# Causal attention units: dividing the probabilities before they are turned, in place of scaling the value product

## The chip, the cores and the metric

The kernel runs on one core of a Trainium2 chip. The metric is device time in microseconds (us) of one execution. TensorE is called PE here, its weight loads PEld, VectorE DVE, ScalarE ACT, GpSimd POOL and SyncE SP, as in the profile.

## The reference, cut to what matters

Two attention layers (the first with a sliding window of 128 and sinks, the second causal) and a mixture of experts run over x of 2 x 512 x 256. The change touches the causal layer alone:

```python
def attention(h, wq, wk, wv, wo):            # 32 heads of 64, 8 key and value heads
    ...
    scores = jnp.where(causal, scores, jnp.finfo(scores.dtype).min)
    attn = jax.nn.softmax(scores, axis=-1)
    out = jnp.einsum('bhqk,bhkd->bhqd', attn, v)
    out = out.transpose(0, 2, 1, 3).reshape(b, s, NH * D)
    return out @ wo
```

A softmax row is exp(score - max) divided by the row's sum. The division can be made on the probabilities (128 queries x as many keys as there are) or later, on the product with v.

## The kernel before

The attention work is cut into 128 units. A unit is one key and value head (four query heads) of one tile of 128 queries. Units 0 to 63 belong to the windowed layer, units 64 to 127 to the causal one (`windowed(u)`). A causal unit has `u % 4 + 1` key tiles of 128 keys, so four units in a row have 1, 2, 3 and 4 key tiles; this text calls u % 4 the phase of a unit or step.

Every engine runs its own program, written by hand, as a loop over steps u; step u of an engine works on several units at once. Nothing reorders an engine's instructions: one that waits for a semaphore holds up all that stands behind it. The stages of a causal unit u are:

- PE, step u: `scores` (L1036), four heads, into two banks psS. DVE: `mask_max` (L1714) moves each head to the buffer `probs(u, j)` and takes its maximum. ACT: `exp_head` (L1335) takes the exponential in place and sums it.
- PE, step u+2: `turn_probs(u, k)` (L1046) transposes key tile k of the four heads into psX. `turn_probs(u, 0)` is the second thing that PE does in its step, behind the scores of head 0 of unit u+2; the other key tiles follow later in the step. ACT `probs_hi` and DVE `probs_lo` (L1736) split the result in a high and a low part, and PE `values` (L1069) multiplies by v into psO.
- The division: DVE `denominator` (L1731) takes the reciprocal of the sums, `rden`, in its step u+2. POOL `spread` (L797) writes it out over 256 columns, PE `turn_scale` (L1052, step u+3) transposes that with two matmuls into psO, ACT `scale_of` copies it out as rS, and DVE `scale_out` (L1742) multiplies the value product by it into oS.
- ACT `out_hi` rounds oS to oh, POOL `out_low` (L790) takes the rest, ol, and PE `out_project` (L1085, step u+5) multiplies both by the output weights.

Beside the units, a step can have an item of the projections of later units (`ahead(u)`, L968, L981, L998, L1010): query and key items take six matmuls of 512 columns, value items six of 256.

The order on POOL and on ACT is this. The last instruction of ACT's step u is `out_hi(u - 4)`, behind the fourth exponential of unit u. POOL's step u begins with `out_low(u - 4)`, which waits for just that (`a_oh`); then come weight splits (`low_weights`, L749, L754, L759, in 33 of the steps 65 to 127), in a few steps also the residual (L803, L804) or pieces of a table (L809 to L820), and then `spread(u - 1)`:

```python
def step(u):
    seg, r = divmod(u, SEGU)
    if 0 <= u - 4 < NU:
        out_low(u - 4)
    ...
    if u < NU:
        low_weights(u)
    ...
    if 0 <= u - 1 < NU:
        spread(u - 1)
```

Of the kernel before, what the change touches and what calls it, by code (L numbers as in the profile page):

```python
# [26 lines left out]
ALU = mybir.AluOpType  # L27
ACT = mybir.ActivationFunctionType

P = 128  # L30
# [6 lines left out]
NKV, QM = 8, 4  # L37
# [19 lines left out]
SEGU = NKV * TB  # L57
NU = 4 * SEGU
# [5 lines left out]
def windowed(u):  # L64
    return u < 2 * SEGU
# [85 lines left out]
def build(nc, x, w_attn, wo_attn, b_attn, outb, sinks, w_ffn, wo_ffn, ln1, ln2, gate, w_moe,  # L151
# [4 lines left out]
    with ctx:  # L156
# [9 lines left out]
        def sem(name):  # L166
            return ctx.enter_context(nc.semaphore(name))
# [42 lines left out]
        rden = sb_att("rden", [P, 4, QM])  # L210
# [19 lines left out]
        oS = sb_att("oS", [P, 2, 2 * P])  # L230
# [14 lines left out]
        def probs(u, j):  # L245
            n = keys(u) * P
            at = PROB[u % TB] + j * n
            return pbuf[:, at:at + n]
# [63 lines left out]
        psO = bank("psO")  # L312
# [57 lines left out]
        v_rden = sem("v_rden")  # L370
        v_pl = sem("v_pl")
        v_os = sem("v_os")
# [14 lines left out]
        a_exp = sem("a_exp")  # L387
# [17 lines left out]
        g_pl = sem("g_pl")  # L405
        g_ol = sem("g_ol")
        g_rx = sem("g_rx")
        s_mod = sem("s_mod")
        s_trig = sem("s_trig")
        s_pj = sem("s_pj")  # L410
# [31 lines left out]
        def wait(eng, signal, value):  # L442
            if value > 0:
                eng.wait_ge(signal, value)

        def apart(eng):
            eng.nop(nofuse=True)
# [274 lines left out]
        def _(pool):  # L722
            G = nc.gpsimd
# [68 lines left out]
            def spread(u):  # L792

                pool.wait_ge(v_rden, u + 1)
                wait(pool, s_rx, u)
                apart(pool)
                G.tensor_copy(rdenx[:, :].rearrange("p (h d) -> p h d", h=QM),  # L797
                              rden[:, u % 4, :].unsqueeze(2).broadcast_to([P, QM, HD])).then_inc(g_rx, 1)

            def residual(t):  # L800
                pool.wait_ge(v_ye, t + 1)
                apart(pool)
                link(G.tensor_tensor(yN[:, t, :], yN[:, t, :], GA[:, t // TB, :], ALU.mult))  # L803
                G.tensor_tensor(xN[:, t, :], xN[:, t, :], yN[:, t, :], ALU.add).then_inc(g_x, 1)  # L804
# [17 lines left out]
# [4 lines that stand above are left out]
                if seg == 2 and 8 <= r < 20:  # L826
                    tables(r - 8)
                if seg in (1, 2) and 3 <= r < 3 + TB:
                    residual(TB * (seg - 1) + r - 3)
                if turns(u - 1):  # L830
                    rope_low(ahead(u - 1)[:2])
                if u < NU:
                    low_weights(u)
                if turns(u):
                    rope_sum(ahead(u)[:2])
                if 0 <= u - 1 < NU:
                    spread(u - 1)
                if u == SEGU - 1:
                    rows = yg.rearrange("(t p) d -> p t d", p=P)
                    first, end = (MAXT + 2) * 7 // 8, MAXT + 2  # L840
                    pool.dma_start(rows[:, first:end, :], sq[:, :].unsqueeze(1).broadcast_to([P, end - first, D]))\
                        .then_inc(st_y, 16)
                if seg in (0, 2) and 20 <= r < 25:
                    gate_rows(GA if seg == 0 else GB, r - 20)
# [87 lines left out]
        def _(pe):  # L932
# [106 lines left out]

            def turn_probs(u, k):  # L1040
                kt = KT[u] + k + 1
                if k == 0:
                    pe.wait_ge(a_exp, QM * (u + 1))
                wait(pe, v_pl, kt - 2)
                for j in range(QM):
                    last = turn(psX[kt % 2][:, j * P:(j + 1) * P], probs(u, j)[:, k * P:(k + 1) * P], idn[:, :])  # L1046
                last.then_inc(s_X, 1)
# [64 lines left out]
            def step_causal(u):  # L1112
                now = u < NU
                nk = keys(u - 2) if u - 2 < NU else 0
                if now:
                    scores(u, 0)
                if nk > 0:
                    turn_probs(u - 2, 0)
                if now:
                    scores(u, 1)  # L1120
                if u == 2 * SEGU:
                    values(u - 3, 0)
                if u - 3 < NU:
                    values(u - 3, keys(u - 3) - 1)
                if now:
                    scores(u, 2)
                if u - 3 < NU:
                    turn_scale(u - 3)
                if nk > 1:
                    turn_probs(u - 2, 1)  # L1130
                if now:
                    scores(u, 3)
                if now and ahead(u):
                    project(ahead(u))
                if nk > 2:
                    turn_probs(u - 2, 2)
                if nk > 1:
                    values(u - 2, 0)
                if nk > 2:
                    values(u - 2, 1)  # L1140
                if nk > 3:
                    turn_probs(u - 2, 3)
                out_project(u - 5)
                if nk > 3:
                    values(u - 2, 2)
# [156 lines left out]
        def _(act):  # L1302
# [35 lines left out]
            def sink_exp(u):  # L1338
                act.wait_ge(v_es, u + 1)
                wait(act, v_den, u - 3)  # L1340
                nc.scalar.activation(esink[:, u % 4, :], esin[:, u % 4, :], ACT.Exp).then_inc(a_es, 1)
# [7 lines left out]
            def scale_of(u):  # L1349
                act.wait_ge(s_rx, u + 1)  # L1350
                wait(act, v_os, u - 1)
                copy(rS[:, u % 2, :], psO[:, 2 * P:4 * P]).then_inc(a_rx, 1)

            def out_hi(u):
                act.wait_ge(v_os, u + 1)
                wait(act, s_Y, u - 1)
                copy(oh[:, u % 2, :], oS[:, u % 2, :]).then_inc(a_oh, 1)
# [112 lines left out]
            def step_causal(u):  # L1470
                now = u < NU
                nk = keys(u - 2) if u - 2 < NU else 0
                if now:
                    high_weights(u)
                if nk > 0:
                    probs_hi(u - 2, 0)
                if now:
                    exp_head(u, 0)
                if u - 3 < NU:
                    scale_of(u - 3)  # L1480
                if now:
                    exp_head(u, 1)
                if u == 2 * SEGU:
                    sink_exp(u - 1)
                if nk > 1:
                    probs_hi(u - 2, 1)
                if now:
                    exp_head(u, 2)
                if nk > 2:
                    probs_hi(u - 2, 2)  # L1490
                if now and ahead(u):
                    high(ahead(u))
                if nk > 3:
                    probs_hi(u - 2, 3)
                if now:
                    exp_head(u, 3)
                if u - 4 < NU:
                    out_hi(u - 4)
                between(u)
# [131 lines left out]
        def _(dve):  # L1631
            V = nc.vector
# [84 lines left out]
            def sink_in(u):  # L1717
                dve.wait_ge(v_max, QM * (u + 1))
                wait(dve, a_es, u - 3)
                g = u // TB % NKV  # L1720
                V.tensor_tensor(esin[:, u % 4, :], sink_b[:, g * QM:(g + 1) * QM], nmax[:, u % 4, :], ALU.add).then_inc(v_es, 1)
# [16 lines left out]
            def scale_out(u):  # L1738
                dve.wait_ge(s_PV, KT[u + 1])
                wait(dve, g_ol, u - 1)  # L1740
                dve.wait_ge(a_rx, u + 1)
                V.tensor_tensor(oS[:, u % 2, :], psO[:, 0:2 * P], rS[:, u % 2, :], ALU.mult).then_inc(v_os, 1)  # L1742

# [75 lines left out]
            def step_causal(u):  # L1819
                now = u < NU  # L1820
                nk = keys(u - 2) if u - 2 < NU else 0
                if now and ahead(u - 1):
                    take(ahead(u - 1))
                if u - 3 < NU and keys(u - 3) > 3:
                    probs_lo(u - 3, 3)
                if now:
                    mask_max(u, 0)
                    mask_max(u, 1)
                if nk > 0:
                    probs_lo(u - 2, 0)  # L1830
                if u == 2 * SEGU:
                    sink_in(u - 1)
                if now:
                    mask_max(u, 2)
                if u - 3 < NU:
                    scale_out(u - 3)
                if u - 2 < NU:
                    denominator(u - 2)
                if nk > 1:
                    probs_lo(u - 2, 1)  # L1840
                if now:
                    mask_max(u, 3)
                if nk > 2:
                    probs_lo(u - 2, 2)
                between(u)
# [303 lines left out]
```

## Time and profile before

| what | value |
|---|---|
| median of three runs | 1084.35 us (1083.75 to 1085.33) |
| the profiled execution | 1083.23 us, span of its instructions 1081.7 us |
| PE, PEld busy | 966.4 us (89%), 904.5 us (84%) |
| DVE, ACT, POOL busy | 788.6 us, 751.7 us, 463.4 us |
| mean granted clock of PE | 0.951 of full speed |
| steps 65 to 127 | about 423 to 804 us of the span |

The share of busy time is an average over stages: the causal steps are the stretch from about 416 to 820 us of the span. In a row of the timeline the first number is the start, the second the time taken; `xN` merges N instructions alike.

### The profile page before, as it was taken

The page shows a single profiled execution, that of the slowest core. Times are in us where ns is not written, and L with a number is a line of the kernel's source. Part 1 is how long each engine was busy: PE and PEld are TensorE (multiplying, and loading weights), DVE is VectorE, ACT ScalarE, POOL GpSimd, SP SyncE. Part 2 cuts the span into 40 slices and gives each one's busy share as a digit, 9 for nine tenths or more (in the row PEclk, how much of TensorE's full clock was granted, in tenths as well). Part 3 has the DMA queues.
Part 4 walks back from the last instruction along what each step waited for, and adds up shares of the span by engine and source line. Part 5 has one row for each costly group of instructions (what it writes and reads, how often), then busy time and mean ns, then how long its engine had stood idle before and what let it go on. Part 6 is the DMA issues. An engine that isn't in the chain of part 4 may idle for free.

```text
span 1081.7 us, 22953 instructions
## 1 busy us (share of the span) xinstructions
PE 966.4 (89%) x6862; PEld 904.5 (84%) x6862; DVE 788.6 (73%) x2303; ACT 751.7 (69%) x2120; POOL 463.4 (43%) x548
## 2 busy tenths in 40 slices
PE   4759999999889899999999999999997489999991
PEld 2549888999779799988999999999986389999991
DVE  6639999889888777777776777777764746666646
ACT  2248878888778688788888788877885245565641
POOL 2246658868556443433354233222323733222243
PEclk8869999999999899999999999999998689999996
DMA  9668798787554686546456654544303265655323
GB/s 184 158 161 253 221 219 224 226 261 145 165 127 121 164 214 172 142 108 172 122 128 175 150 136 138 136 118 147 79 2 111 90 220 155 174 169 171 115 65 106
DMA packets 146574, 166.18 MB, mean 154 GB/s; under 512 B 79555, under 2 KB 101315, under 8 KB 141331
## 3 DMA queue, kind: packets, MB, share of 16 engines
q1 hardware_dynamic: 130131, 143.92, 51.1%
q0 software_dynamic: 3536, 10.82, 3.1%
q10 hardware_dynamic: 12784, 9.97, 2.9%
q8 instruction: 56, 0.92, 0.4%
q14 instruction: 67, 0.55, 0.2%
HBM read 105.88 MB, written 58.79 MB: 152 GB/s over the span
## 4 chain that ended last, share of the span: by engine, by line
PE 59%; DVE 17%; ACT 10%; issue 8%; DMA 2%; POOL 2%; SPq 1%; DVEq 1%; ACTq 0%; POOLq 0%
PE psO L1069 14%; PE psS L1036 10%; PE psX L1046 9%; PE psP L968 6%; PE psY L1085 6%; ACT wgt_hi L1303 3%; DVE pbuf L1714 3%; DVE gated L2033 2%; PE psO L1052 2%; PE psS L1221 2%; PE psX L1221 2%; PE psP L998 2%; DVE pTl L1736 2%; DVE den L1728 1%; PE psP L981 1%
## 5 line engine op out<-in xcount | busy, mean ns | idle before, releaser
L1335 ACT ACTIVATE pbuf<-pbuf,nmax 128x256 f32<-128x256 f32 (+3 forms) x512 | 263.9, 517 | 39.1 <-DVE nmax L1714 38.1
L1036 PE MATMUL psS<-kT,qE 128*128 128x256 f32 (+3 forms) x1024 | 239.1, 318 | 26.7 <-DVE nmax L1714 25.8
L1714 DVE CUSTOM_DVE_ANT_0 pbuf<-psS,mcau 128x256 f32<-128x256 f32 (+3 forms) x512 | 219.8, 434 | 49.4 <-PE psS L1036 44.0
L1736 DVE TENSOR_TENSOR pTl<-psX,pTh 128x512 fp32r<-128x512 f32 x272 | 186.8, 687 | 73.3 <-ACT pTh L1303 72.3
L1303 ACT ACTIVATE pTh<-psX 128x512 fp32r<-128x512 f32 x272 | 160.4, 590 | 57.9 <-PE psO L1069 40.3
L1036 PEld LDWEIGHTS psS<-kT,qE 128*128 128x128 f32 x1024 | 162.2, 194 | 39.0 <-DVE nmax L1714 34.0
L1069 PE MATMUL psO<-pTh,vpad 128*128 128x256 f32 x1088 | 186.9, 294 | 5.0 <-DVE oS L1742 3.2
L790 POOL TENSOR_TENSOR ol<-oS,oh 128x256 fp32r<-128x256 f32 x128 | 94.9, 741 | 200.1 <-ACT oh L1303 195.6
L1046 PE MATMUL psX<-idn,pbuf 128*128 128x128 f32 x1088 | 162.7, 275 | 8.4 <-ACT pbuf L1335 5.6
L1069 PEld LDWEIGHTS psO<-pTh,vpad 128*128 128x128 f32 x1088 | 149.7, 190 | 13.4 <-DVE oS L1742 6.9
L1046 PEld LDWEIGHTS psX<-idn,pbuf 128*128 128x128 f32 x1088 | 126.9, 142 | 15.0 <-ACT pbuf L1335 5.8
L797 POOL COPY rdenx<-rden 128x256 f32<-128x256 f32 x128 | 50.9, 398 | 162.8 <-DVE rden L1731 126.0
L1069 PE MATMUL psO<-pTl,vpad 128*128 128x256 f32 x544 | 109.2, 282 | 0.0
L1335 ACT ACTIVATION_READ_ACCUMULATOR pbuf<-pbuf,nmax 128x1 f32 x512 | 98.3, 192 | 0.0
L1069 PEld LDWEIGHTS psO<-pTl,vpad 128*128 128x128 f32 x544 | 83.8, 189 | 0.0
L1303 ACT ACTIVATE hTh<-gated 128x320 fp32r<-128x320 f32 x64 | 30.2, 471 | 69.8 <-DVE gated L2033 69.8
L1085 PE MATMUL psY<-woh,oh 128*128 128x256 f32 x256 | 75.2, 294 | 3.1 <-POOL ol L790 3.1
L1085 PE MATMUL psY<-wol,oh 128*128 128x256 f32 x256 | 72.6, 284 | 0.0
L1085 PE MATMUL psY<-woh,ol 128*128 128x256 f32 x256 | 72.6, 284 | 0.0
L891 POOL TENSOR_TENSOR wgt_lo<-mrawB,wgt_hi 128x768 fp32r<-128x768 f32 x14 | 25.7, 1836 | 95.7 <-ACT wgt_hi L1303 95.7
L1303 ACT ACTIVATE rS<-psO 128x256 f32<-128x256 f32 x128 | 48.3, 377 | 24.5 <-PE psO L1052 23.5
L1742 DVE TENSOR_TENSOR oS<-psO,rS 128x256 f32<-128x256 f32 x128 | 53.7, 419 | 13.2 <-ACT rS L1303 10.7
(290 smaller groups left out, 2366.9 us busy)
## 6 DMA issues: line engine op xcount, KB each, us to landing
qd<-st SPq DMA_DIRECT2D x32, 1024.0 KB, 4.5
qE<-qd SPq DMA_DIRECT2D x128, 256.0 KB, 5.9
mrawV<-in_w_moe SPq DMA_DIRECT2D x32, 384.0 KB, 3.5
mrawB<-in_w_moe SPq DMA_DIRECT2D x32, 384.0 KB, 3.4
kT<-kd SPq DMA_DIRECT2D x64, 128.0 KB, 4.2
kT<-kd SPq DMA_DIRECT2D x32, 256.0 KB, 4.2
kd<-st SPq DMA_DIRECT2D x7, 1024.0 KB, 4.8
xg<-sq ACTq DMA_DIRECT2D x7, 640.0 KB, 5.1
```

The source lines that it names most:

```text
L790: G.tensor_tensor(ol[:, u % 2, :], oS[:, u % 2, :], oh[:, u % 2, :], ALU.subtract).then_inc(g_ol, 1)
L797: G.tensor_copy(rdenx[:, :].rearrange("p (h d) -> p h d", h=QM), rden[:, u % 4, :].unsqueeze(2).broadcast_to([P, QM, HD])).then_inc(g_rx, 1)
L968: last = mm(ps[:, :], w[:, g % 2, k, i * P:(i + 1) * P], a[:, k, b * SEQ:(b + 1) * SEQ], start=(n == 1), stop=(n == 3 * KC))
L1036: last = mm(psS[j % 2][:, 0:n], qE[:, g % 2, j, t * P:(t + 1) * P], kT[:, g % 2, c, k0:k0 + n], start=(c == 0), stop=(c == 1))
L1046: last = turn(psX[kt % 2][:, j * P:(j + 1) * P], probs(u, j)[:, k * P:(k + 1) * P], idn[:, :])
L1069: last = mm(psO[:, 0:2 * P], vpad[:, quad % 2, c, kv, at:at + 2 * HD], pairs(pT)[:, r], start=(k == 0 and n == 0), stop=(k == keys(u) - 1 ...
L1085: last = mm(psY[t // 2][:, t % 2 * D:(t % 2 + 1) * D], a[:, u % 2, i * P:(i + 1) * P], w[:, g % 2, i * D:(i + 1) * D], start=(first and n ...
L1303: copy = lambda o, i: nc.scalar.activation(o, i, ACT.Copy)
L1335: nc.scalar.activation(pj, pj, ACT.Exp, bias=nmax[:, u % 4, j:j + 1], scale=-1.0, accum_out=sums[:, u % 4, j:j + 1]).then_inc(a_exp, 1)
L1714: V.tensor_tensor_reduce(probs(u, j), psS[j % 2][:, 0:n], mcau[:, SEQ - n:], -SCALE, 3e38, ALU.add, ALU.min, nmax[:, u % 4, j:j + 1]).then ...
L1736: V.tensor_tensor(pTl[:, kt % 2, :], psX[kt % 2][:, :], pTh[:, kt % 2, :], ALU.subtract).then_inc(v_pl, 1)
L1742: V.tensor_tensor(oS[:, u % 2, :], psO[:, 0:2 * P], rS[:, u % 2, :], ALU.mult).then_inc(v_os, 1)
```

## The change

For causal units the scaling of the value product goes: no `spread`, no `turn_scale`, no `scale_of`; `scale_out` becomes a plain copy of psO to oS. In place of it the probabilities are multiplied by the reciprocal where they lie, heads 0 to 2 by POOL (`share_heads`, three instructions of 128 x 128 to 128 x 512) and head 3 by ACT (`share_head`, one). The denominator moves one step earlier on DVE, from step u+2 to step u+1, between `probs_lo(u - 2, 0)` and the third `mask_max`. `turn_probs(u, 0)` now waits for both multiplications (`g_sc`, `a_sc`) and not for the exponentials alone. `share_heads(u - 1)` stands where `spread(u - 1)` stood in POOL's step u; `share_head(u - 1)` stands behind the second exponential of ACT's step u. Windowed units stay as they are.

```diff
+            def share_heads(u):
+
+                pool.wait_ge(v_rden, u + 1)
+                for j in range(QM - 1):
+                    apart(pool)
+                    last = G.tensor_scalar(probs(u, j), probs(u, j), rden[:, u % 4, j:j + 1], None, ALU.mult)
+                last.then_inc(g_sc, 1)
...
                 if 0 <= u - 1 < NU:
-                    spread(u - 1)
+                    if windowed(u - 1):
+                        spread(u - 1)
+                    else:
+                        share_heads(u - 1)
...
             def turn_probs(u, k):
                 kt = KT[u] + k + 1
-                if k == 0:
+                if k == 0 and windowed(u):
                     pe.wait_ge(a_exp, QM * (u + 1))
+                elif k == 0:
+                    pe.wait_ge(g_sc, u - 2 * SEGU + 1)
+                    pe.wait_ge(a_sc, u - 2 * SEGU + 1)
...
-                if u - 3 < NU:
+                if windowed(u - 3):
                     turn_scale(u - 3)
...
+            def share_head(u):
+
+                act.wait_ge(v_rden, u + 1)
+                act.wait_ge(a_exp, QM * (u + 1))
+                pj = probs(u, QM - 1)
+                nc.scalar.activation(pj, pj, ACT.Copy, scale=rden[:, u % 4, QM - 1:QM]).then_inc(a_sc, 1)
...
-                if u - 3 < NU:
+                if windowed(u - 3):
                     scale_of(u - 3)
...
+                if u > 2 * SEGU and u - 1 < NU:
+                    share_head(u - 1)
...
+                if not windowed(u):
+                    V.tensor_copy(oS[:, u % 2, :], psO[:, 0:2 * P]).then_inc(v_os, 1)
+                    return
...
+                if u == 2 * SEGU + 1:
+                    denominator(u - 2)
+                if u > 2 * SEGU and u - 1 < NU:
+                    denominator(u - 1)
                 if now:
                     mask_max(u, 2)
                 if u - 3 < NU:
                     scale_out(u - 3)
-                if u - 2 < NU:
+                if u == 2 * SEGU:
                     denominator(u - 2)
```

## Rows read from the trace of the kernel before

**Rows 1.** Windows: length, busy us (count) of PE, PEld, DVE, ACT, POOL; clock, DMA.

```profile
560.00:620.00 60.00, 59.85 (x450) 56.26 (x449) 42.59 (x130) 48.56 (x138) 23.04 (x29) 1.00 0.58 143
```

**Rows 2.** Waits from 420 to 805 us: engine, tile, releaser: total, times, longest.

```profile
POOL ol L790 <- ACT oh L1303: 155.8, 61, 4.3
POOL rdenx L797 <- DVE rden L1731: 94.7, 58, 4.5
...
PEld psO L1069 <- DVE oS L1742: 4.5, 8, 1.2
```

**Rows 3.** Timeline of PE: first transposes of steps 66, 96 to 99, 127; scale turn of step 95.

```profile
428.79 0.60 PE L1046 MATMUL psX<-idn,pbuf 128*128 128x128 f32 x4
...
614.14 0.38 PE L1052 MATMUL psO<-idn,rdenx 128*128 128x128 f32 x2
614.36 0.60 PE L1046 MATMUL psX<-idn,pbuf 128*128 128x128 f32 x4
...
617.29 0.62 PE L1046 MATMUL psX<-idn,pbuf 128*128 128x128 f32 x4
...
623.98 0.60 PE L1046 MATMUL psX<-idn,pbuf 128*128 128x128 f32 x4
...
632.00 0.60 PE L1046 MATMUL psX<-idn,pbuf 128*128 128x128 f32 x4
...
635.61 0.60 PE L1046 MATMUL psX<-idn,pbuf 128*128 128x128 f32 x4
...
804.13 0.60 PE L1046 MATMUL psX<-idn,pbuf 128*128 128x128 f32 x4
```

**Rows 4.** Timeline of ACT: the last instruction of step 95.

```profile
618.21 0.40 ACT L1303 ACTIVATE oh<-oS 128x256 fp32r<-128x256 f32 x1
```

**Rows 5.** Timeline of POOL: starts of steps 65, 95 to 98, 126.

```profile
428.74 0.73 POOL L790 TENSOR_TENSOR ol<-oS,oh 128x256 fp32r<-128x256 f32 x1 [1.83 <-ACT oh L1303]
...
618.76 0.74 POOL L790 TENSOR_TENSOR ol<-oS,oh 128x256 fp32r<-128x256 f32 x1 [2.60 <-ACT oh L1303]
...
624.48 0.74 POOL L790 TENSOR_TENSOR ol<-oS,oh 128x256 fp32r<-128x256 f32 x1 [2.96 <-ACT oh L1303]
625.18 1.29 POOL L749 TENSOR_TENSOR wql<-wqraw,wqh 128x512 fp32r<-128x512 f32 x1
...
631.95 0.74 POOL L790 TENSOR_TENSOR ol<-oS,oh 128x256 fp32r<-128x256 f32 x1 [4.34 <-ACT oh L1303]
...
636.95 0.74 POOL L790 TENSOR_TENSOR ol<-oS,oh 128x256 fp32r<-128x256 f32 x1 [1.09 <-ACT oh L1303]
...
805.83 0.74 POOL L790 TENSOR_TENSOR ol<-oS,oh 128x256 fp32r<-128x256 f32 x1 [1.09 <-ACT oh L1303]
```

**Rows 6.** Groups by line and shape, 420 to 805 us: count, busy us, mean ns, idle.

```profile
L797 POOL COPY rdenx<-rden 128x256 f32<-128x256 f32 x63 | 25.0, 397 | 94.7 <-DVE rden L1731 94.7
L759 POOL TENSOR_TENSOR wol<-woraw,woh 128x512 fp32r<-128x512 f32 x16 | 20.7, 1295 | 0.5 <-POOL sinT L813 0.5
...
L803 POOL TENSOR_TENSOR yN<-yN,modb 128x256 f32<-128x256 f32 x4 | 2.9, 736 | 0.0
...
L736 POOL TENSOR_SCALAR cB<-modb 128x512 f32<-128x512 f32 x1 | 1.9, 1943 | 0.0
...
L742 POOL TENSOR_SCALAR modb<-modb 128x512 f32<-128x512 f32 x1 | 1.5, 1494 | 0.0
...
L813 POOL TENSOR_SCALAR sinT<-sinT 128x128 f32<-128x128 f32 x1 | 0.5, 529 | 0.0
```

**Rows 7.** The same view for ACT.

```profile
L1303 ACT ACTIVATE rS<-psO 128x256 f32<-128x256 f32 x62 | 23.6, 380 | 16.2 <-PE psO L1052 15.6
```

**Rows 8.** Busy time and granted clock (PEclk) around two idle spells of PE.

```profile
289.60:293.20 3.60, 0.02 (x1) 0.02 (x1) 3.53 (x9) 0.63 (x3) 0.15 (x1) 1.00 0.29 74
293.20:297.20 4.00, 4.00 (x16) 3.52 (x17) 3.89 (x13) 3.44 (x14) 2.37 (x3) 0.60 0.00 0
...
60.00:64.00 4.00, 3.22 (x9) 2.67 (x10) 0.18 (x1) 0.00 (x0) 0.68 (x1) 0.50 0.53 205
```

More of the change, by code:

```diff
@@ L407, in build @@
         g_rx = sem("g_rx")
+        g_sc = sem("g_sc")
+        a_sc = sem("a_sc")
         s_mod = sem("s_mod")
```

## Prediction

> **What bounds the kernel now.** I read the windows first, to find the engine that has no slack in the causal steps: in 60 us of them PE is busy for 59.85 us at the full granted clock (2.4 GHz), while POOL is busy for 23.04 us [rows 1]. So what is taken from PE there shortens the kernel, as long as PE is not made to wait. The waits say the same from the other side [rows 2]: the largest wait of PE or its weight loads in 385 us is 4.5 us, and the large ones are POOL's, 155.8 us for ACT's oh and 94.7 us for the reciprocal. POOL looks like an engine with room. What matters is when it has that room, so I read the timelines of PE, ACT and POOL against each other over four steps [rows 3 to 5]. They show how late in its own step POOL runs. ACT ends step 95 with oh, which ends at 618.21 + 0.40 = 618.61 us [rows 4]; POOL's step 95 begins with `out_low` 0.15 us later, at 618.76 [rows 5]. By then PE has begun the first transposes of step 96, at 617.29 [rows 3]. POOL's step 95 begins 1.47 us after that. For the steps 96, 97 and 98 the same difference, POOL's start of the step less PE's first transposes of the next step, is 624.48 - 623.98 = 0.50, 631.95 - 632.00 = -0.05 and 636.95 - 635.61 = 1.34 us [rows 3, 5]. I took it for all 62 pairs, from the first (428.74 - 428.79) to the last (805.83 - 804.13): the sum is 36.2 us.
>
> In the kernel before this costs nothing: `spread(u - 1)`, behind `out_low(u - 4)` in POOL's step u, is read by PE in the middle of step u+2, more than a step later. In the changed kernel `share_heads(u - 1)` stands in the same place, and PE wants it for `turn_probs(u - 1, 0)`, the second thing in its step u+1. That is the transpose against which I measured: at the moment at which PE comes to the wait, POOL has mostly not even begun the step in which the multiplications stand last.
>
> **The chain that the change makes.** From step to step it closes into a ring. PE's transposes of step u let ACT and DVE work; PE's fourth scores, or its item and the values, release ACT's last exponentials and copies of step u; `out_hi(u - 4)` follows; POOL's `out_low(u - 4)` waits for it; then the weight splits, then the three multiplications; and only then PE may turn in step u+1. ACT and DVE do little in that time, since the next probabilities reach them through PE. So the new distance of two turns is the old one plus the terms below, and I sum those over the 64 waits that the change adds (units 64 to 127).
>
> 1. Lateness of POOL's step: 36.2 us for 62 pairs, so 37 us for 64.
> 2. `out_low` itself, now on the path: 624.48 to 625.18 is 0.70 us from its start to the next instruction's [rows 5], times 64 is 45 us.
> 3. What stands between it and the multiplications: a weight split in 33 of these steps, 1.29 us each (L749 [rows 5], L759 [rows 6]), 43 us; the residual's two instructions in four steps, 0.74 us each [rows 6], 6 us; table pieces in twelve steps, of which the largest tensor_scalar took 0.53 us [rows 6], about 5 us in all. Together 54 us.
> 4. The multiplications. POOL has no such instruction with a per-partition operand in the trace. The nearest are tensor_scalar with one operation and a constant, 0.529 us at 128 columns and 1.494 at 512 [rows 6]. On the line through both, 256 and 384 columns cost 0.85 and 1.17 us. A unit has three, and each width comes 16 times: 48 x (0.53 + 0.85 + 1.17 + 1.49) = 194 us. The ends: the nearest row below is POOL's copy at 256 columns, 0.397 us; in proportion to the columns that gives 48 x 1.99 = 96 us. The nearest above is the tensor_scalar with two operations, 1.943 us at 512 [rows 6], 1.30 times as long: 252 us. I take 194, by the rows that have the same operation, one constant in place of one operand.
> 5. The signal from POOL's end to PE: 0.15 us, as from ACT's end to POOL's start in the pair above [rows 4, 5], times 64 is 10 us.
> 6. What goes. PE's two transposes of the scale hold the next group back by 614.36 - 614.14 = 0.22 us [rows 3]. They are on the ring where PE works without a break until ACT's last copy, which I take for phases 0 and 1: 32 x 0.22 = 7 us. In the other phases DVE and ACT set the end of the step and they cost nothing. PE's wait for oS, 4.5 us [rows 2], goes, since `scale_out` no longer waits for rS. Together 12 us off.
>
> That is 37 + 45 + 54 + 194 + 10 - 12 = 328 us.
>
> 7. The clock. Added to what PE waits now, each step has PE idle for lateness + 0.70 + split + multiplications + 0.15: 1.34 + 0.70 + 3 x 0.85 + 0.15 = 4.7 us after phase 2 (6.0 with a split), 1.47 + 0.70 + 3 x 1.17 + 0.15 = 5.8 after phase 3, 0.50 + 0.70 + 1.29 + 3 x 1.49 + 0.15 = 7.1 after phase 0, 3.7 after phase 1. After a spell of 3.6 us without PE work the granted clock of the following 4 us was 0.60 [rows 8]: for 3.2 of these 4 us PE ran at 1.2 GHz and lost 1.6 us of work. If that follows each wait it is 64 x 1.6 = 102 us, of which I take 100. The ends are nothing and, if the clock stays low through a whole step, as it did at 0.50 in a stretch with 3.22 of 4 us busy [rows 8], all PE work of phases 0 and 1: 16 x (6.69 + 8.02 - 0.44) = 228 us, with the distances 617.29 to 623.98 and 623.98 to 632.00 [rows 3].
>
> Sum: 1083.2 (the profiled execution) + 328 + 100 = 1511 us. That execution lies 1.1 us under the median of the runs, which changes nothing at this size.
>
> The rest of the change I cost at nothing, each with its cover. On DVE the reciprocal comes a step earlier; it waits for exponentials that `probs_lo(u - 2, 0)` in front of it already needed (ACT makes the copy which that reads after them), so no new wait, and the plain copy is no longer than the multiplication. On ACT a copy of 0.380 us [rows 7] goes and one of 128 to 512 columns comes, within a few tenths of it; the wait for the reciprocal is one for DVE work that stands behind the second `mask_max`, and ACT is then in the second exponential, which needs that same `mask_max`. If the cover fails, it is some 0.3 us in steps of phases 3 and 0, about 10 us. No DMA is added or moved past another; SP's loads wait for the same splits, later.
>
> **The rule that speaks against term 4.** The trace has 2.5 ns for each column of a one-operand tensor_scalar on POOL, (1494 - 529) / 384 [rows 6]. The Trainium skill, GPSIMD Engine Reference, section 4.1 (Engine selection), says that elementwise work with two inputs is about twice as slow on GpSimd as on VectorE, while work with one input runs at roughly line rate. The rows for tensor_scalar disagree, the copy's row agrees; by that rule the sum would be that of the second rival below.
>
> **The rivals.**
>
> - POOL's order binds as above, the multiplication with a per-partition operand being dearer, as the two-operation row: 58 us more, 1569. For it: an operand must be fetched from memory for each partition. Against it: that is once for an instruction.
> - POOL's order binds, but the multiplications run like the copy: 194 - 96 = 98 us less, and idle spells shorter by 1.5 us on average, of which about a third then leaves the clock alone, 35 us less: 1378. For it: the copy's row, and the rule just named. Against it: three tensor_scalar rows of this trace.
> - PE never waits, because POOL's multiplications end before PE comes to them; then only term 6 counts, with all steps: 64 x 0.22 + 4.5 = 19 us less, 1064, faster. For it: POOL is idle for over half of these steps [rows 1]. Against it: the place decides. It would need the multiplications done before PE's first transposes of step u+1, and `out_low`, in front of them, begins after these in three of four steps [rows 3, 5]. It decides only if `share_heads` gets ahead of ACT's end of the step by more than its own length, 1.6 to 4.5 us.
>
> **How the numbers follow.** Chances: as forecast 0.70, dearer multiplications 0.14, cheap ones 0.13, PE never waits 0.03. Without the clock's term the forecast would be 1411, with its far end 1639. The range 1350 to 1610 takes in the cheap and the dear multiplications and the clock from nothing to a good part of its far end; 1.7 in 10 is left out. About 0.2% is what a measurement of this kernel can tell from no change. Faster by more: 0.02; within it: 0.01, the last rival with some cost on ACT; slower: 0.97.
>
> **What the profile after would show.** PE's longest wait is in `turn_probs`, at its first transposes, 64 times, for POOL's multiplication, 3.5 to 7 us each, longest behind units with four key tiles. POOL's row of waits for ACT's oh stays, and its start of a step comes right after ACT's end. The causal stretch takes about twice its time; the stretches before 416 us and the experts do not change. PE's clock there is well under 1. The multiplications show about 0.53, 0.85, 1.17 and 1.49 us. I am wrong if POOL begins its multiplications before ACT's oh of the same step, if PE's waits are shorter than 2 us, or if the wait is mostly for ACT's head.

## The result, and the profile after

The changed kernel takes 1522.2 us (median of 8 runs, 1519.2 to 1523.8), the kernel before 1084.05 (median of 8). The ratio is 1.4039, with an interval of 1.4019 to 1.4058. The forecast was 1511. The profiled execution has a span of 1521.6 us, 439.9 more than that of before.

The head of its page and the slices (each digit is the busy share of a slice in tenths, PEclk the granted clock in tenths):

```profile
span 1521.6 us, 22822 instructions
PE 1087.1 (71%) x6734; PEld 1011.0 (66%) x6734; DVE 791.5 (52%) x2303; ACT 775.3 (51%) x2120; POOL 640.1 (42%) x676
...
PE   5599999898965566556656656655666655799994
...
PEclk8799999999997787778786767887877776799997
```

DVE has only 2.9 us more work and ACT 23.6. POOL has 176.7 more, and is still idle for 58% of the span. PE has 128 matmuls fewer, and is busy for 120.7 us longer. From about slice 12 to slice 33 it is busy for only five to seven tenths, and its clock falls with it. The waits from 420 to 1240 us say for whom (total, times, longest); they answer to [rows 2], where PE had no wait of this kind:

```profile
POOL ol L792 <- ACT oh L1319: 501.4, 63, 10.6
...
PEld psX L1062 <- POOL pbuf L807: 332.1, 62, 8.6
PE psX L1062 <- POOL pbuf L807: 314.9, 62, 8.4
```

L807 is `share_heads`, L1062 `turn_probs`, L792 `out_low`, L1319 ACT's copies (`oh` among them). Over all of the trace there are 64 such waits of PE:

```profile
PE psX L1062 <- POOL pbuf L807: 325.2, 64, 8.4
```

Read the first row with the others: POOL keeps PE waiting for 325 us, and is itself waiting for ACT for 501 us. Here an engine that sits idle is what the others wait for, because its work stands in the wrong place in its queue. Two steps of the timeline, engine by engine, and one wait more of PE show the place (start, length, in brackets the idle time before and its releaser; answers to [rows 3 to 5]):

```profile
953.95 0.41 ACT L1319 ACTIVATE oh<-oS 128x256 fp32r<-128x256 f32 x1
...
945.72 1.11 PE L1062 MATMUL psX<-idn,pbuf 128*128 128x128 f32 x4 [4.62 <-POOL pbuf L807]
...
961.12 1.12 PE L1062 MATMUL psX<-idn,pbuf 128*128 128x128 f32 x4 [6.75 <-POOL pbuf L807]
...
974.53 0.66 PE L1062 MATMUL psX<-idn,pbuf 128*128 128x128 f32 x4 [3.53 <-POOL pbuf L807]
...
948.12 0.17 DVE L1756 RECIPROCAL rden<-sums 128x4 f32<-128x4 f32 x1
...
941.28 0.72 POOL L792 TENSOR_TENSOR ol<-oS,oh 128x256 fp32r<-128x256 f32 x1 [8.02 <-ACT oh L1319]
941.99 3.68 POOL L807 TENSOR_SCALAR pbuf<-pbuf,rden 128x384 f32<-128x384 f32 x3
...
954.51 0.72 POOL L792 TENSOR_TENSOR ol<-oS,oh 128x256 fp32r<-128x256 f32 x1 [8.84 <-ACT oh L1319]
955.19 1.26 POOL L751 TENSOR_TENSOR wql<-wqraw,wqh 128x512 fp32r<-128x512 f32 x1
956.43 4.64 POOL L807 TENSOR_SCALAR pbuf<-pbuf,rden 128x512 f32<-128x512 f32 x3
```

Follow it from PE's transposes at 945.72. The reciprocal for the next unit is ready at 948.29. POOL has been idle since its multiplications ended at 945.67, but `out_low` stands first in its step and waits for `oh`, the last thing that ACT does in its step, from 953.95 to 954.36. Then come `out_low`, a weight split, and the three multiplications from 956.43 to 961.07, 8 us after their operand was there. PE, idle since 954.37, turns at 961.12. That is the ring that the prediction drew, link by link.

The groups by line and shape (count, busy us, mean ns, idle) answer to the terms of [rows 6, 7]:

```profile
L807 POOL TENSOR_SCALAR pbuf<-pbuf,rden 128x512 f32<-128x512 f32 x48 | 74.2, 1563 | 0.0
L807 POOL TENSOR_SCALAR pbuf<-pbuf,rden 128x384 f32<-128x384 f32 x48 | 58.9, 1241 | 0.4 <-POOL sinT L823 0.4
L807 POOL TENSOR_SCALAR pbuf<-pbuf,rden 128x256 f32<-128x256 f32 x48 | 43.5, 923 | 0.2 <-POOL sinT L823 0.2
L807 POOL TENSOR_SCALAR pbuf<-pbuf,rden 128x128 f32<-128x128 f32 x48 | 28.2, 603 | 0.0
L1767 DVE COPY oS<-psO 128x256 f32<-128x256 f32 x64 | 26.8, 419 | 1.1 <-PE psO L1085 1.1
L1375 ACT ACTIVATE pbuf<-pbuf,rden 128x512 f32<-128x512 f32 x16 | 11.5, 722 | 2.4 <-DVE rden L1756 1.2
```

And windows behind two of the waits, and over 300 us (length; busy time and count of PE, PEld, DVE, ACT and POOL; clock, DMA share, GB/s; answer to [rows 1, 8]):

```profile
961.10:965.10 4.00, 3.98 (x19) 3.98 (x20) 1.63 (x7) 2.01 (x6) 0.00 (x0) 0.50 0.00 0
965.10:971.00 5.90, 5.90 (x43) 5.26 (x42) 3.26 (x7) 3.89 (x10) 0.20 (x1) 0.99 0.02 4
974.50:978.50 4.00, 3.97 (x18) 3.87 (x19) 2.17 (x8) 3.24 (x7) 0.00 (x0) 0.62 0.00 0
600.00:900.00 300.00, 183.60 (x997) 169.01 (x998) 100.89 (x307) 120.91 (x318) 114.96 (x125) 0.76 0.26 67
```

After 6.75 us without work PE ran 4 us at half its clock (1.2 GHz) and completed 19 matmuls; in the next 5.9 us, at 2.4 GHz, 43. After the wait of 3.53 us, the 4 us that follow had 0.62.

### The profile page after: what moved, and what is told of

Same layout as the page of the kernel before. It is cut to its first block, busy times and chain, and to the rows that moved or that the text cites. A ratio compares the mean times of both kernels' runs of the same rounds, so it can differ in the third digit from the quotient of the medians.

```text
span 1521.6 us, 22822 instructions
## 1 busy us (share of the span) xinstructions
PE 1087.1 (71%) x6734; PEld 1011.0 (66%) x6734; DVE 791.5 (52%) x2303; ACT 775.3 (51%) x2120; POOL 640.1 (42%) x676
## 4 chain that ended last, share of the span: by engine, by line
PE 47%; POOL 20%; DVE 11%; ACT 10%; issue 9%; DMA 2%; SPq 1%; DVEq 1%; POOLq 0%; ACTq 0%
POOL pbuf L807 13%; PE psO L1085 11%; PE psX L1062 10%; PE psS L1049 8%; PE psP L981 5%; ACT pbuf L1351 2%; ACT wgt_hi L1319 2%; POOL ol L792 2%; PE psY L1101 2%; DVE pbuf L1739 2%; DVE gated L2065 2%; POOL wol L761 1%; ACT oh L1319 1%; PE psP L1011 1%; PE psS L1237 1%
## 5 line engine op out<-in xcount | busy, mean ns | idle before, releaser
L1062 PE MATMUL psX<-idn,pbuf 128*128 128x128 f32 x1088 | 209.9, 330 | 332.7 <-POOL pbuf L807 325.2
L1319 ACT ACTIVATE pTh<-psX 128x512 fp32r<-128x512 f32 x272 | 161.4, 593 | 461.5 <-PE psX L1062 393.4
L1062 PEld LDWEIGHTS psX<-idn,pbuf 128*128 128x128 f32 x1088 | 155.0, 170 | 357.4 <-POOL pbuf L807 342.8
L792 POOL TENSOR_TENSOR ol<-oS,oh 128x256 fp32r<-128x256 f32 x128 | 94.0, 735 | 556.8 <-ACT oh L1319 546.9
L1049 PE MATMUL psS<-kT,qE 128*128 128x256 f32 (+3 forms) x1024 | 281.2, 367 | 24.4 <-DVE nmax L1739 23.0
L1049 PEld LDWEIGHTS psS<-kT,qE 128*128 128x128 f32 x1024 | 201.0, 237 | 35.4 <-DVE nmax L1739 29.7
L1085 PE MATMUL psO<-pTh,vpad 128*128 128x256 f32 x1088 | 214.4, 326 | 1.8 <-DVE oS L1770 1.0
L807 POOL TENSOR_SCALAR pbuf<-pbuf,rden 128x128 f32<-128x128 f32 (+2 forms) x192 | 204.9, 1082 | 0.6 <-POOL sinT L823 0.6
L1085 PEld LDWEIGHTS psO<-pTh,vpad 128*128 128x128 f32 x1088 | 179.3, 224 | 8.3 <-DVE oS L1767 2.0
L1085 PEld LDWEIGHTS psO<-pTl,vpad 128*128 128x128 f32 x544 | 98.9, 223 | 0.0
L1319 ACT ACTIVATE hTh<-gated 128x320 fp32r<-128x320 f32 x64 | 30.2, 471 | 69.6 <-DVE gated L2065 69.6
L787 POOL TENSOR_TENSOR st<-tmp,st 128x512 fp32r<-128x512 f32 x38 | 48.2, 1289 | 28.4 <-ACT st L1319 28.4
L981 PE MATMUL psP<-hTh,wqh 128*128 128x512 f32 x120 | 54.1, 451 | 3.3 <-issue 3.3
```

The costliest lines, as they stand in the source:

```text
L787: G.tensor_tensor(st[:, 1, r, :], tmp[:, 2 * r, :], st[:, 0, r, :], ALU.subtract).then_inc(g_pl, 1)
L792: G.tensor_tensor(ol[:, u % 2, :], oS[:, u % 2, :], oh[:, u % 2, :], ALU.subtract).then_inc(g_ol, 1)
L807: last = G.tensor_scalar(probs(u, j), probs(u, j), rden[:, u % 4, j:j + 1], None, ALU.mult)
L981: last = mm(ps[:, :], w[:, g % 2, k, i * P:(i + 1) * P], a[:, k, b * SEQ:(b + 1) * SEQ], start=(n == 1), stop=(n == 3 * KC))
L1049: last = mm(psS[j % 2][:, 0:n], qE[:, g % 2, j, t * P:(t + 1) * P], kT[:, g % 2, c, k0:k0 + n], start=(c == 0), stop=(c == 1))
L1085: last = mm(psO[:, 0:2 * P], vpad[:, quad % 2, c, kv, at:at + 2 * HD], pairs(pT)[:, r], start=(k == 0 and n == 0), stop=(k == keys(u) - 1 ...
```

## The experiments

All are changes to the changed kernel, unless it is said that one stands on another experiment. The numbers behind a median are the ratio to the kernel before, run on the same chip, and its interval. Most of the code cuts leave out the conditions around the calls.

**The order alone.** `share_heads` is put first in POOL's step, ahead of `out_low`:

```diff
 def step(u):
+    if 0 <= u - 1 < NU and not windowed(u - 1):
+        share_heads(u - 1)
     if 0 <= u - 4 < NU:
         out_low(u - 4)
...
         if windowed(u - 1):
             spread(u - 1)
-        else:
-            share_heads(u - 1)
```

> Edit: in POOL's step u the three multiplications of unit u-1 stand ahead of out_low(u-4) and the weight splits, not behind them. Theory (the place in POOL's order makes the ring: out_low waits for the end of ACT's step): the multiplications begin right after the reciprocal, some 2.5 us behind PE's first transposes of the step, and only their own length is left on the path; PE's waits at its first transposes fall under 2 us, the granted clock goes back to nearly 1, and the time to about 1090 to 1130. Rival (POOL is just too slow for this work, wherever it stands): only lateness, out_low and the splits leave the path, 37 + 45 + 54 = 136 us, and the time stays near 1385.

1116.1 us, 1.0301 (1.0258 to 1.0344). Waits from 425 to 830 us, and a window:

```profile
POOL pbuf L807 <- DVE rden L1756: 54.2, 50, 2.2
...
PE psX L1062 <- POOL pbuf L807: 37.0, 45, 1.7
...
600.00:830.00 230.00, 205.81 (x1500) 187.73 (x1499) 150.17 (x471) 179.63 (x489) 158.78 (x157) 1.00 0.44 114
```

Of the 438 us that the change costs, 406 go with nothing but this move: the same instructions, with the same operands. PE's waits for POOL fall from 325 us to 41 over all of the trace, 37 of them in these rows, and the clock is whole again. Now it is the reciprocal that POOL waits for at its multiplications.

**The length alone.** The order of the changed kernel, but POOL multiplies only the first column of each of its heads:

```diff
-G.tensor_scalar(probs(u, j), probs(u, j), rden[:, u % 4, j:j + 1], None, ALU.mult)
+G.tensor_scalar(probs(u, j)[:, 0:1], probs(u, j)[:, 0:1], rden[:, u % 4, j:j + 1], None, ALU.mult)
```

> Edit: order as in the changed kernel, but POOL multiplies only the first column of each of its three heads, so the division of the others is left out. Theory: the ring stays, and loses only the length of the multiplications, 205 us less 192 instructions of about 0.23 us (44 us), 161 us; with idle spells of 2.3 to 4 us in place of 3.5 to 6.8 part of the clock's term goes too, 30 to 80 us: 1280 to 1330. Rival (the multiplications are the whole loss): nearly all of the 438 us goes, about 1110.

1322.7 us (one run). The multiplications from 430 to 1000 us, and PE's wait for them from 420 to 1050:

```profile
L807 POOL TENSOR_SCALAR pbuf<-pbuf,rden 128x1 f32<-128x1 f32 x171 | 45.1, 285 | 0.6 <-POOL sinT L823 0.6
...
PE psX L1062 <- POOL pbuf L807: 170.9, 63, 4.6
```

With almost nothing to multiply PE still waits 171 us in the same place, and the kernel is 239 us slower than before. The 192 multiplications left take 55 us together (192 x 285 ns), so by an estimate from these rows most of this wait would stay if they took no time at all: a faster multiplication could not have saved this order.

**The clock alone.** PE turns the identity into the psX bank that it is about to write, in a number fitted to the length of each phase's wait, before it waits:

```diff
 elif k == 0:
+    if u > 2 * SEGU + 2:
+        wait(pe, v_pl, kt - 2)
+        for _ in range((28, 34, 42, 60)[u % 4]):
+            turn(psX[kt % 2][:, 0:P], idn[:, :], idn[:, :])
     pe.wait_ge(g_sc, u - 2 * SEGU + 1)
```

> Edit: ahead of the wait for the multiplications PE makes 28, 34, 42 or 60 idle transposes (by phase of the unit) into the bank that it is about to write, work that is added and read by nobody, about 2.7 to 5.6 us. Theory (PE's clock falls in the waits and about 100 us of the loss is PE at 1.2 GHz): the granted clock of the stretch goes from 0.77 to near 1 and the time falls by 70 to 110 us, to 1410 to 1450, though PE has more to do. Rival (slow matmuls are hidden behind ACT and POOL in the ring): the clock rises and the time stays within 15 us of 1522, or grows.

1424.7 us, 1.3156 (1.3101 to 1.3211): 97.5 us less than the changed kernel. The window that answers to the last one above:

```profile
600.00:900.00 300.00, 279.95 (x2240) 265.11 (x2240) 114.41 (x355) 137.54 (x376) 134.42 (x139) 0.99 0.31 79
```

Work that nobody reads makes the kernel 6% faster than the same kernel without it. The granted clock of these 300 us went from 0.76 to 0.99, and I see nothing else that the filling can give, since it adds work to PE and changes nothing on the other engines.

**The cover of the rest.** First POOL's multiplications and PE's wait for them are left out; then ACT's as well, so that PE waits for the exponentials alone:

```diff
-    else:
-        share_heads(u - 1)
...
-    pe.wait_ge(g_sc, u - 2 * SEGU + 1)
```

```diff
-    pe.wait_ge(a_sc, u - 2 * SEGU + 1)
+    pe.wait_ge(a_exp, QM * (u + 1))
...
-    share_head(u - 1)
```

> Edit: POOL's three multiplications and PE's wait for them are left out (three of four heads are not divided); ACT's head, the plain copy and the earlier reciprocal stay. Theory (POOL's wait is the whole loss and the rest of the change is a small gain, 64 x 0.22 us of PE and 4.5 us of waits): 1064, with 1055 to 1075 as bounds, clock near 1 in the stretch. Rival (ACT's head or the moved reciprocal cost time of their own): at or above the 1084 of before, with PE waiting for ACT in its first transposes.

> Edit: no probabilities are multiplied at all (POOL's and ACT's heads and both waits of PE left out, so nothing is divided); the plain copy and the earlier reciprocal stay. The run without POOL's multiplications took 1075 where 1064 was worked out. Theory A (ACT's head, behind the second exponential, delays the split of the second key tile and costs the missing 11 us): 1062 to 1067. Theory B (ACT's head is hidden, and the 19 us of term 6 were too many, since in half of the steps ACT and DVE set the pace): 1072 to 1078.

1075.3 us, 0.9931 (0.9907 to 0.9954), and 1070.5 us, 0.9878 (0.9861 to 0.9896). The first is just above the bounds that I gave (1055 to 1075), and the second lies between its two theories. So the removed half of the change is worth some 14.3 us, and ACT's one head takes 5 to 6 of it back (4.8 between the two medians, 5.8 when each is taken against the kernel before on its own chip). The largest waits of PE and its weight loads that are left in the causal steps of the two:

```profile
PEld psO L1082 <- DVE pTl L1758: 7.4, 11, 1.7
```

```profile
PEld psO L1082 <- DVE oS L1762: 4.4, 8, 0.9
```

**The reciprocal earlier.** On top of the first experiment DVE takes the denominator behind the first `mask_max` instead of behind `probs_lo(u - 2, 0)`; and then the same move without the new order on POOL:

```diff
     mask_max(u, 0)
+    denominator(u - 1)
     mask_max(u, 1)
...
     probs_lo(u - 2, 0)
-    denominator(u - 1)
```

> Edit: multiplications ahead of out_low, and the reciprocal behind the first mask_max of DVE's step, not behind probs_lo of the unit before. Theory (what is left of the ring in the run with the multiplications first is DVE's way to the reciprocal, 1.3 to 2 us that the exponentials do not need): PE's 37 us of waits for POOL fall under 10 and the time to 1070 to 1085, at or under the kernel before. Rival (the exponentials are not ready any earlier, or POOL's own length of 4.5 us binds): 1105 to 1116.

> Edit: the changed kernel with the reciprocal moved up as in the two runs above, POOL's order left as it is. Theory (the reciprocal is long there when out_low lets POOL go on): no gain, 1515 to 1525. Rival (the reciprocal is part of the ring as it stands): 64 x 1 us or more less, under 1460.

With the new order it gives 1096.3 us, 1.0104 (1.0090 to 1.0118), some 20 us less than without it, but not the 1070 to 1085 that I expected. With the old order it gives 1522.9 us (one run) against 1522.2: nothing, with PE's wait as it was:

```profile
PE psX L1062 <- POOL pbuf L807: 319.8, 63, 8.5
```

Of two things that stood late, only the later one counts. Why the first of the two fell short is in its timeline; DVE's reciprocal, PE's transposes and POOL:

```profile
617.37 0.17 DVE L1756 RECIPROCAL rden<-sums 128x4 f32<-128x4 f32 x1
...
621.25 0.66 PE L1062 MATMUL psX<-idn,pbuf 128*128 128x128 f32 x4 [0.44 <-POOL pbuf L807]
...
616.50 0.73 POOL L792 TENSOR_TENSOR ol<-oS,oh 128x256 fp32r<-128x256 f32 x1 [3.50 <-ACT oh L1319]
617.20 1.29 POOL L761 TENSOR_TENSOR wol<-woraw,woh 128x512 fp32r<-128x512 f32 x1
618.48 2.72 POOL L807 TENSOR_SCALAR pbuf<-pbuf,rden 128x256 f32<-128x256 f32 x3
```

The reciprocal is ready at 617.54, but POOL is in the split until 618.48, behind the `out_low` of the step before, which waited 3.5 us for ACT's last copy. First in the step is not ahead of that: the same link still binds, a step earlier. PE's waits left for POOL from 425 to 815 us are 17.8 us, its weight loads' 26.4.

**ACT's head later.** On top of that, `share_head` goes behind ACT's second split of the transposed probabilities:

```diff
-    share_head(u - 1)
     if nk > 1:
         probs_hi(u - 2, 1)
+    share_head(u - 1)
```

> Edit: as the run with the early reciprocal, and ACT's head stands behind the split of the second key tile, not in front of it. Theory A (ACT's head in front of that split is what keeps the kernel from 1064): 5 to 11 us under that run, 1062 to 1075. Theory B (it is hidden): within 3 us of that run.

1094.7 us, 1.0086 (1.0067 to 1.0105): 1.5 us less, within the spread of the runs. Where ACT's head stands matters little.

**Other shares of the four heads.** With POOL still late by a head, work was moved from it to the others, all on top of the early reciprocal (without the later head of ACT): two heads on POOL and one on DVE behind `probs_lo(u - 2, 0)`; three on DVE and none on POOL; two on POOL and two on ACT.

```diff
+def share_dve(u):
+    dve.wait_ge(v_rden, u + 1)
+    for j in (2,):
+        apart(dve)
+        last = V.tensor_scalar(probs(u, j), probs(u, j), rden[:, u % 4, j:j + 1], None, ALU.mult)
+    last.then_inc(v_sc, 1)
...
     probs_lo(u - 2, 0)
+    share_dve(u - 1)
```

> Edit: as the run with the early reciprocal, but POOL multiplies two heads and DVE the third, behind probs_lo of the first key tile. Theory (in that run, 1096, only POOL's length is too much: a third of it less, 0.5 to 1.5 us a unit, takes PE's 26 us of waits away, and DVE has the room): 1072 to 1080, under the 1085 of before. Rival (DVE's multiplication and POOL's hold each other up, or DVE's later maxima put off the scores): 1085 or more.

> Edit: no multiplication on POOL; DVE multiplies three heads behind probs_lo of the first key tile, ACT the fourth as before. Theory (DVE is idle for more than a quarter of the causal steps and its multiplication from and to the on-chip buffer is shorter than POOL's 0.59 to 1.55 us): 1072 to 1085. Rival (three of them in one place delay the next maximum and the split of the second key tile, which PE waits for): 1090 or more.

> Edit: as the run with the early reciprocal, but POOL multiplies two heads and ACT two. Theory (POOL's length is what is left): PE's waits for POOL fall as with DVE's help, but ACT, busy for over four fifths of these steps, gets 0.3 to 0.6 us more in front of the second split: 1080 to 1092. Rival (ACT has the room): 1072 to 1078.

1088.8 us, 1.0047 (1.0031 to 1.0063); 1106.7 us, 1.0210 (1.0187 to 1.0234); 1092.7 us, 1.0082 (1.0063 to 1.0101). The first was expected at 1072 to 1080 and the second at 1072 to 1085, so both went the way of their rivals; the third came out just above its 1080 to 1092. One row of PE's weight loads over the whole span for each, in this order:

```profile
PEld psO L1087 <- DVE oS L1777: 14.8, 25, 1.4
```

```profile
PEld psO L1084 <- DVE oS L1774: 35.2, 34, 2.0
```

```profile
PEld psO L1085 <- DVE pTl L1763: 17.3, 21, 1.4
```

In all three PE now waits less for the transposes and more at the value product, psO: with the early reciprocal alone its weight loads waited 3.8 us there for oS and 6.2 for pTl. On DVE a head in front of `scale_out` makes the copy to oS late (3 heads more than one). On ACT a second head stands ahead of the next split, for which DVE's `probs_lo` waits; that this alone makes pTl late is read from the order and was not tried by itself. The timeline of the first shows this happen, and more than it:

```profile
449.55 1.29 POOL L752 TENSOR_TENSOR wql<-wqraw,wqh 128x512 fp32r<-128x512 f32 x1
449.75 1.17 DVE L1765 TENSOR_SCALAR pbuf<-pbuf,rden 128x128 f32<-128x128 f32 x1
...
451.18 0.41 DVE L1777 COPY oS<-psO 128x256 f32<-128x256 f32 x1
...
451.65 0.62 PE L1087 MATMUL psO<-pTh,vpad 128*128 128x256 f32 x3 [0.45 <-DVE oS L1777]
...
475.33 1.23 POOL L808 TENSOR_SCALAR pbuf<-pbuf,rden 128x128 f32<-128x128 f32 x2
...
476.14 0.28 DVE L1765 TENSOR_SCALAR pbuf<-pbuf,rden 128x128 f32<-128x128 f32 x1
```

The same DVE instruction took 1.17 us when it began inside a POOL split, and 0.28 when it began inside the second of POOL's two multiplications. Behind the long one, the copy to oS was late, and PE waited 0.45 us for it.

**The order that these point to.** Two heads on POOL, first in its step; head 2 on DVE, behind `scale_out`; head 3 on ACT, behind its second split; the denominator behind the first `mask_max`. Against the first of the three just told:

```diff
     probs_lo(u - 2, 0)
-    share_dve(u - 1)
...
     scale_out(u - 3)
+    share_dve(u - 1)
...
-    share_head(u - 1)
     probs_hi(u - 2, 1)
+    share_head(u - 1)
```

> Edit: as the run with two heads on POOL and one on DVE (1089), but DVE's head stands behind the plain copy of psO and ACT's head behind the split of the second key tile. Theory (in that run DVE's head delays the copy, for which PE waited 13.1 us): those waits go back to some 4 us, 1076 to 1082, under the 1084 of before; the floor is the 1070.5 of the run without any multiplication. Rival (what is gained at the copy is lost at the split of the second key tile, behind which DVE's head now stands in front): 1085 to 1092.

1076.5 us against 1084.65 on the same chip, 0.9928 (0.9905 to 0.9951): the whole change, 0.7% faster than the kernel before. The largest waits of PE's weight loads from 425 to 810 us, and a window:

```profile
PEld psX L1064 <- POOL pbuf L808: 7.3, 12, 1.0
PEld psO L1087 <- DVE pTl L1771: 4.6, 7, 1.4
PEld psO L1087 <- DVE oS L1777: 3.6, 6, 0.8
...
600.00:780.00 180.00, 177.41 (x1317) 165.08 (x1316) 142.16 (x445) 153.84 (x429) 105.97 (x107) 1.00 0.50 130
```

PE is busy for 177.4 of 180 us, in which it has nothing to do for the division any more. The wait for the copy to oS, 14.8 us in the first of the three, is 3.6. Two moves went in at once here; what DVE's and ACT's give separately was not tried in this arrangement.

## Why the prediction was right, and where its terms were off

The mechanism held: POOL's multiplications stand behind `out_low`, which waits for the end of ACT's step, while PE wants them at the start of its next one. The first two experiments show it from both sides, by the place (406 us back) and by the length (239 us of loss left with one column). The signs that the prediction named are there: 64 waits of PE at the first transposes, on average 5.1 us, the longest 8.4, where the residual's two instructions and a split stand in POOL's step ahead of a unit with four key tiles (I had said 3.5 to 7); POOL's wait for `oh` stays; and the stretch from the first to the last of these transposes grew from 375 us [rows 3] to 820 (434.65 to 1255.02), about twice its time. The sizes of the terms, over all 64 waits of the trace:

- Term 1, lateness: 37 forecast. POOL's start of `out_low` less the start of PE's idle time sums to 17 us (-0.46 to 1.54 each). The lateness of before was no constant of the order. Why it shrank is not shown: a slower PE, which ends its part of the step later, would do it, but with one column, where the clock fell less (0.89 over the span in place of 0.84), it is 18 us, hardly more.
- Terms 2 and 3, `out_low` and what stands behind it: 45 and 54 forecast, 45 and 55 measured.
- Term 4, the multiplications: 194 forecast, 28.2 + 43.5 + 58.9 + 74.2 = 204.8 measured. From 128 to 512 columns the slope is (1563 - 603) / 384 = 2.5 ns for a column, that of [rows 6]; each is 0.07 us longer than the constant's, at 128 columns as at 512, so the operand costs once for an instruction and not once for a column, as the argument against the dearer rival had it. The row with one constant was the right neighbour. The Trainium skill, GPSIMD Engine Reference, section 4.1, has one-input work at about line rate on GpSimd; by that the second rival would have come, and these rows don't bear it out.
- Term 5, the signal: 10 forecast, 3.6 measured (0.06 each; 961.07 to 961.12 in the rows above). The 0.15 from ACT to POOL was the wrong pair of engines.
- These five are 325 us, forecast 340.
- Term 6, what goes: 12 forecast. Without any multiplication the kernel gains 14.3 us (11 to 15 by its interval), but not by the sum that I made. PE's busy time fell by 13.7 us (966.4 to 952.7), which is the 0.22 us of the scale's transposes in nearly all 64 steps (64 x 0.22 = 14), not in 32. The weight loads' wait for oS, 4.5 us [rows 2], which I had going, stayed: 4.4 in that run, without rS. The 19 us of the third rival were too many by about that.
- Term 7, the clock: 100 forecast, and filling the waits gave back 97.5. The cost itself is somewhat larger. PE's busy time is 120.7 us longer (966.4 to 1087.1), although transposes worth 14 us went, and filling left 62.4 us of waits and a clock of 0.98 from 420 to 1150 us. So the term is between 98 and about 135. What the other terms leave of the 438 us, 438 - 325 + 14 = 127, lies between; it is a remainder and no measurement. No run fixes it closer, since the filling was fitted by phase and not by wait.

PE is idle for 319 us more (115.3 to 434.5 of the spans) and busy for 121 more, which makes the 440 of the span as it must; the five terms, 325, are that idle time but for some small waits that went. The forecast was 11 us short because the clock (by the remainder, 27) and the multiplications (11) were undersized by more than the lateness (20) and the signal (6) were oversized and the gain undersized (2). That errors of some 38 and 29 us nearly cancelled, so that the sum came within 11 of 438, is luck; that the ring is there and costs hundreds of us is not.

Two of the things costed at nothing were not quite that. ACT's head costs 5 to 6 us when POOL's part is gone; the prediction had about 10 for that case. The place of the reciprocal cost nothing in the changed order, as forecast, but 20 us as soon as POOL's order was mended. Of the rivals, both on the multiplications' speed fell with their rows, and PE waited 64 times where the third had it never wait. In the last version that third rival's condition is nearly met, and its time is 1076.5.

## What to carry to other kernels

Before work is given to an engine with idle time, look at what stands ahead of it in that engine's queue and what that waits for: here an instruction of 0.7 us that waited for the end of another engine's step turned 3 us of spare work into 5 us of waiting, 64 times, and its place alone was worth 406 us. A consumer that comes to the result early in its step wants it off the queue of an engine whose step begins late. When such a wait is taken away, the next in line (the reciprocal, the copy to oS) shows only then, so price a repair with its successor in view.

## What the runs showed of the hardware that I had not expected

**DVE inside a POOL split.** With one head on DVE ahead of `scale_out`, its 128-column multiplication lasted from 0.28 to 1.30 us. The nine longest of the 64 (0.93 to 1.43 us, all shapes) all ran beside one of POOL's two-input instructions, which the multiplications are not, and ended 0.1 to 0.3 us after it; in the last version the longest was 0.73. Beside POOL's multiplications, which have one input, the picture is mixed: of the 44 that began inside one, 15 took longer by a quarter or more than the shortest of their shape, and 26 within 12% of it. Two of 384 columns:

```profile
716.75 2.56 POOL L808 TENSOR_SCALAR pbuf<-pbuf,rden 128x384 f32<-128x384 f32 x2
717.48 0.73 DVE L1765 TENSOR_SCALAR pbuf<-pbuf,rden 128x384 f32<-128x384 f32 x1
...
764.51 2.53 POOL L808 TENSOR_SCALAR pbuf<-pbuf,rden 128x384 f32<-128x384 f32 x2
765.05 0.41 DVE L1765 TENSOR_SCALAR pbuf<-pbuf,rden 128x384 f32<-128x384 f32 x1
```

The Trainium skill, SBUF — State Buffer, section "SBUF: two separate sides", says that a VectorE instruction that uses two ports (in a 2-port perf mode, or with two inputs in SBUF) shares a pair of ports with GpSimd, and that the one that begins first holds the pair for its whole instruction. The pair at 449.55 and 449.75 agrees, but for the last 0.2 us (the DVE instruction ended 0.08 after POOL's, and its shortest time is 0.28); the pairs at 475.33 and 476.14 and at 764.51 and 765.05, with a one-input POOL instruction, show no such hold. In which mode the DVE instruction ran, no row here says. How much of the 12 us between the two versions is due to it was not separated.

**Other rows.** A plain DVE copy of 256 columns from PSUM takes 419 ns, the same as the multiplication that it replaced (419 in the kernel before, L1742), so nothing is saved on DVE by not multiplying. ACT's copy with a scale for each partition takes 722 ns at 512 columns, half of POOL's 1563. And behind a wait of 6.75 us PE's clock was at 0.50 for 4 us and at 0.99 in the 5.9 after them, which the row from which term 7 was made (0.60 after 3.6 us, [rows 8]) did not show in full.
